# Two graph layers on eight cores: mean-centring moved into weight 0 and the residual, a new order of the last slabs, and loads into the room of the column sums

### Which function is being tuned?

```python
h = relu(layernorm(x))                      # over the 128 features, eps 1e-5
a = adj + I
d = rsqrt(a.sum(axis=1))
x = x + (d[:, None] * a * d[None, :]) @ (h @ W0) + b0
h = relu(layernorm(x))
w = where(adj < 1, exp(-(1/adj - 1)**2 / 0.5), 0)
x = x + w @ (h @ W1 + B1)
```

### Which lines change?

1. **Centring.** Weight 0 gets its row means subtracted, and they are kept as a 129th column, so that the support is centred over the features and carries its mean beside it. The projections go to PSUM in trios of tiles (3 x 129 columns) in five banks, and the centred tokens use two banks in turn. The residual (x + b0 scaled, plus support) is centred too: VectorE adds the bias (GpSimd did), gets the sums over features with `accum_out`, and subtracts the mean. `mix_out` and the seven products of `centre1` for slabs 0 to 6 are gone: ReLU and Square read the finished bank. For the own slab the mean takes the place of feature 0, and two products with fixed matrices turn it back (`turn_own`, and one in `whole_own`).
2. **Order.** The slabs are finished in the order 0, 1, 2, 3, 4, 7, 5, 6; `layer1` takes 0 to 5, then 7, then 6. The pipeline's lags are 1 (variance), 2 (W1) and 3 (layer 1) instead of 2, 3 and 5.
3. **Room.** The column sums' buffer (6 cells) now lies behind the 89 slots as slots 89 to 94; a load may go there once the row whose columns it held is folded.
4. **Layout constants.** AGAIN, OWN_LOAD, EDGE_TILES, DEGREE_AT, HEADS, ACC_EARLY and the times in `place()` are other numbers. The cells loaded again for group 13 are 2 instead of 7, with one each for groups 10 and 12.

```diff
-SLOTS = 89
+BASE = 89
+SLOTS = BASE + (STEPS - 2) // STEP_T
-AGAIN = {13: 7, STEPS: STEPS, STEPS + 1: STEPS}
-OWN_LOAD = [7, 8, 9, 10, 11, 11, 11, 13]
-EDGE_TILES = {8: 2, 9: 2, 10: 6, 11: 4, 12: 2, 13: 4, 15: 2, 16: 2, 17: 2, 18: 4, 19: 2}
+AGAIN = {10: 1, 12: 1, 13: 2, STEPS: STEPS, STEPS + 1: STEPS}
+OWN_LOAD = [7, 8, 9, 10, 11, 12, 13, 13]
+EDGE_TILES = {8: 4, 9: 2, 10: 6, 11: 4, 12: 2, 13: 2, 14: 2, 16: 4, 17: 2, 19: 4}
-HEADS = [(1, 4), (1, 2), (3, 1), (4, 0), (1, 3), ...
+HEADS = [(3, 4), (2, 0), (3, 1), (4, 4), (1, 3), ...
+PROJECT_LAG, LAYER1_LAG, RESIDUAL_LEAD = 2, 3, 1
+ORDER = [0, 1, 2, 3, 4, OTHER, 5, 6]
...
+        if slot >= BASE and n <= row_end[last_group(slot)]:
+            return False
...
+                if load.over_sums >= 0:
+                    sp.wait_ge(row_folded, sum(folds(n) for n in range(load.over_sums + 1)))
...
-                    last = pe.matmul(bank[j % OTHER][:, tile_cols(t)], relu[j % 2][:, tile_cols(t)], weight[0][:, :],
-                                     start=True, stop=True)
-                last.then_inc(projected, 1)
+                    k = j * SLAB_T + t
+                    if k % TRIO == 0 and k // TRIO >= TRIO_BANKS:
+                        pe.wait_ge(support_raw, k // TRIO - TRIO_BANKS + 1)
+                    pe.matmul(trio_out(k), relu[j % 2][:, tile_cols(t)], weight[0][:, :], start=True, stop=True)\
+                      .then_inc(projected, 1)
...
-            def centre1(j):
-                pe.wait_ge(mixed_out, j + 1)
-                pe.matmul(bank[j][:, :], centre[:, :], mixed_own if j == OTHER else mixed[j % 2],
-                          start=True, stop=True).then_inc(centred1, 1)
+            def turn_own():
+                pe.wait_ge(made, 16)
+                pe.wait_ge(mixed_out, 1)
+                pe.matmul(bank[OTHER][:, :], from_rest_centred[:, :], mixed_own, start=True, stop=True).then_inc(centred1, 1)
...
-            LAGS = ((finish, 0), (centre1, 1), (spread_out, 2), (project1, 3), (layer1, 5))
+            for n in range(SLABS):
+                finish(n)
+                for stage, lag in ((spread_out, 1), (project1, PROJECT_LAG), (layer1, LAYER1_LAG)):
+                    if n >= lag:
                         stage(n - lag)
+                if ORDER[n] == OTHER:
+                    turn_own()
+            spread_out(SLABS - 1)
+            project1(SLABS - 2)
...
+            whole_own()
+            project1(SLABS - 1)
+            for n in range(SLABS - 3, SLABS):
+                layer1(n)
...
+            def residual(n):
+                j, tokens = ORDER[n], xb[n % XB]
...
+                dve.tensor_tensor(tokens, tokens, bias[0][:, :].unsqueeze(1).to_broadcast([P, SLAB_T, D]), ALU.add).then_inc(biased, 1)
+                dve.wait_ge(biased, n + 1)
                 for t in range(SLAB_T):
...
+                    last = dve.scalar_tensor_tensor(tokens[:, t, :], tokens[:, t, :], droot[:, k:k + 1], support[:, k, 0:D],
+                                                    ALU.mult, ALU.add, accum_out=token_sum[:, t:t + 1])
+                last.then_inc(residual_scaled, 1)
+                dve.wait_ge(residual_scaled, n + 1)
+                dve.tensor_scalar(token_mean[:, :], token_sum[:, :], 1.0 / D, None, ALU.mult).then_inc(mean_ready, 1)
...
+                dve.tensor_tensor(residual_own[:, :, 0:D] if j == OTHER else tokens, tokens,
+                                  token_mean[:, :].unsqueeze(2).to_broadcast([P, SLAB_T, D]), ALU.subtract)\
+                   .then_inc(residual_ready, 1)
...
-            LAGS = ((residual, -2), (var_out, 2), (refine_rstd, 2), (give_message, 3))
+            LAGS = ((residual, -RESIDUAL_LEAD), (var_out, 1), (give_message, PROJECT_LAG), (refine_rstd, 1))
```

More of the change, by code:

```diff
@@ L43 @@
 RECIPS = 3
+TRIO = 3
+TRIO_BANKS = 5
+TRIOS = (TILES + TRIO - 1) // TRIO
 XB = 3
@@ L84, in __init__ @@
         self.kind, self.cells = kind, cells
-        self.slots, self.after, self.over, self.over_tokens = [], 0, -1, False
+        self.slots, self.after, self.over, self.over_tokens, self.over_sums = [], 0, -1, False, -1
 def order_of_loads():
@@ L123, in order_of_products @@
     work += [("own", s) for s in sorted(set(OWN_PRODUCT)) if s >= STEPS]
-    for j in range(OTHER):
-        work += [("cells", g, (2 * j, 2 * j + 1)) for g in range(STEPS, PAIRS)]
+    for j in ORDER:
+        if j != OTHER:
+            work += [("cells", g, (2 * j, 2 * j + 1)) for g in range(STEPS, PAIRS)]
     return work
@@ L213, in free_at @@
         last = use[slot]
-        product = product_end[last] if last >= 0 else TOKENS_END if slot >= XT0 else 0
+        product = product_end[last] if last >= 0 else TOKENS_END if XT0 <= slot < BASE else 0
+        if slot >= BASE:
+            product = max(product, done[row_end[last_group(slot)]][1] + SUM_TIME)
         return product if holder[slot] is None else max(product, sum_end[holder[slot]])
@@ L244, in place @@
         while cells:
-            ratings, free = [rated(c, load.kind, n) for c in cells], [0 if use[x] >= len(product_end) else free_at(x) for x in range(SLOTS)]
+            ratings = [rated(c, load.kind, n) for c in cells]
+            free = [0 if all(r[x] is None for r in ratings) else free_at(x) for x in range(SLOTS)]
             options = {m: best_slots(cells[:m], ratings, free) for m in range(len(cells), 0, -1)}
@@ L255, in place @@
             part.over = max((holder[x] for x in slots if holder[x] is not None), default=-1)
-            part.over_tokens = any(holder[x] is None and x >= XT0 for x in slots)
+            part.over_tokens = any(holder[x] is None and XT0 <= x < BASE for x in slots)
+            part.over_sums = max(map(last_group, slots))
             loads.append(part)
@@ L316, in graph_layers @@
         rstd1 = rstd0
+        flat = store[:, :, :, :].rearrange("p s a w -> p (s a w)")
+        col_sum = flat[:, BASE * CELL:SLOTS * CELL]
         relu = [col_sum[:, n * SLAB:(n + 1) * SLAB] for n in range(2)]
         square = [col_sum[:, (2 + n) * SLAB:(3 + n) * SLAB] for n in range(2)]
-        mixed = [col_sum[:, (4 + n) * SLAB:(5 + n) * SLAB] for n in range(2)]
+        residual_own = col_sum[:, 4 * SLAB:4 * SLAB + SLAB_T * (D + 1)].rearrange("p (t f) -> p t f", f=D + 1)
         mixed_own = own_sum[:, :]
@@ L516, in cell_products @@
                             half = slice(r % 2 * W, r % 2 * W + W)
-                            last = pe.matmul(bank[j][:, half], support[:, k, :], store[:, slot, a, :],
+                            last = pe.matmul(bank[j][:, half], support[:, k, 0:D], store[:, slot, a, :],
                                              start=first and n == 0, stop=False, skip_group_check=True)
@@ L530, in own_pieces @@
                     for k in range(p * PIECE_K, (p + 1) * PIECE_K):
-                        last = pe.matmul(bank[OTHER][:, :], support[:, k, :], own[:, k, :], start=k == pieces[0] * PIECE_K,
+                        last = pe.matmul(bank[OTHER][:, :], support[:, k, 1:D + 1], own[:, k, :], start=k == pieces[0] * PIECE_K,
                                          stop=k == (pieces[-1] + 1) * PIECE_K - 1)
@@ L568, in spread_out, with project1 @@
+            def spread_out(n):
+                j = ORDER[n]
+                pe.wait_ge(squared1, n + 1)
                 for t in range(SLAB_T):
-                    last = pe.matmul(bank[j][:, t:t + 1], square[j % 2][:, tile_cols(t)], share[:, :], start=True, stop=True)
+                    last = pe.matmul(bank[j][:, t:t + 1], square[n % 2][:, tile_cols(t)], share[:, :], start=True, stop=True)
                 last.then_inc(spread1, 1)
-            def project1(j):
-                if j == 0:
+            def project1(n):
+                j = ORDER[n]
+                if n == 0:
@@ L585, in layer1, with whole_own @@
                     pe.wait_ge(weighed, k // EDGE_T + 1)
-                    last = pe.matmul(bank[0][:, :], message[:, k, :], own[:, k, :], start=k == 0, stop=k == TILES - 1)
-                if j == SLABS - 1:
+                    last = pe.matmul(bank[0][:, :], message[:, k, :], own[:, k, :], start=n == 0 and t == 0,
+                                     stop=n == SLABS - 1 and t == SLAB_T - 1)
+                if n == SLABS - 1:
                     last.then_inc(layer1_done, 1)
-            pe.wait_ge(support_ready, STEPS + 1)
-            LAGS = ((finish, 0), (centre1, 1), (spread_out, 2), (project1, 3), (layer1, 5))
[L592 to L599, removed]
-                        stage(n - lag)
+            def whole_own():
+                pe.wait_ge(diag_ready, 1)
+                pe.wait_ge(message_ready, max(PLACE[1], PLACE[2]) + 1)
+                pe.matmul(bank[1][:, :], ones[:, :], diag, start=True, stop=True).then_inc(dbc_ready, 1)
+                pe.matmul(bank[2][:, :], from_rest[:, :], mixed_own, start=True, stop=True).then_inc(x1_turned, 1)
+            pe.wait_ge(support_ready, STEPS + 1)
+            for n in range(SLABS):
+                finish(n)
```

(113 more changed lines are left out.)

109 lines of the change are left out of this document (60 added, 49 removed).

### What does the profiler show before the change?

One profiled execution on the slowest core, in us unless ns is written; L12 is line 12 of the kernel. 1 busy time (PEld: TensorE's weight loads), 2 busy tenths in 40 slices (PEclk: granted clock), 3 DMA queues, 4 the chain that ended last, 5 costly groups with the idle time before them and its releaser, 6 DMA issues.

```text
span 364.5 us, 4623 instructions; the slowest of 8 cores (355.4 to 364.5 us)
## 1 busy us (share of the span) xinstructions
PE 324.6 (89%) x1124; PEld 190.6 (52%) x1124; DVE 238.6 (65%) x370; ACT 157.0 (43%) x359; POOL 14.3 (4%) x20
## 2 busy tenths in 40 slices
PE   4991497948799799999999999799998999999996
PEld 2881243525365364655557475446654567566642
DVE  0389857868687788669879983899203758734330
ACT  3433030300312303303055579348849896999100
POOL 1000000000000000000000000000040413000000
PEclk9997579987899699999999999699999999999999
DMA  6999999999999998989598697898950121000000
GB/s 181 335 316 349 339 329 349 339 331 337 330 348 343 322 333 267 310 259 338 179 282 242 168 291 252 235 314 238 283 201 0 58 59 30 2 1 0 3 0 29
DMA packets 22649, 81.30 MB, mean 223 GB/s; under 512 B 2400, under 2 KB 2912, under 8 KB 17504
## 3 DMA queue, kind: packets, MB, share of 16 engines
q1 hardware_dynamic: 21616, 79.96, 68.4%
q10 hardware_dynamic: 1008, 1.05, 0.9%
HBM read 80.74 MB, written 0.26 MB: 222 GB/s over the span
## 4 chain that ended last, share of the span: by engine, by line
PE 46%; DMA 29%; ACT 8%; DVE 7%; issue 6%; SPq 4%; DVEq 0%; ACTq 0%
DMA store<-adj_cells 29%; PE bank L512 22%; PE bank L517 8%; PE bank L586 7%; PE bank L531 4%; DVE row_part L778 2%; SPq L429 2%; DVE store L834 2%; ACT store L663 2%; ACT store L660 1%; PE bank L577 1%; PE bank L494 1%; SPq L409 1%; PE bank L563 1%; DVE row_part L788 1%
## 5 line engine op out<-in xcount | busy, mean ns | idle before, releaser
L512 PE MATMUL bank<-store,support 128*128 128x512 f32 x320 | 153.0, 622 | 5.2 <-ACT support L649 2.9
L512 PEld LDWEIGHTS bank<-store,support 128*128 128x128 f32 x320 | 62.3, 199 | 72.7 <-issue 71.7
L517 PE MATMUL bank<-store,support 128*128 128x256 f32 x256 | 65.0, 403 | 11.6 <-DMA store<-adj_cells 6.6
L517 PEld LDWEIGHTS bank<-store,support 128*128 128x128 f32 x256 | 51.7, 204 | 29.8 <-issue 23.4
L778 DVE TENSOR_TENSOR row_part<-row_part,store 128x1024 f32<-128x1024 f32 x42 | 51.4, 1224 | 19.7 <-DMA store<-adj_cells 17.0
L623 ACT ACTIVATE degree<-bank 128x2 f32<-128x2 f32 (+1 forms) x15 | 2.6, 172 | 134.0 <-PE bank L494 129.9
L531 PE MATMUL bank<-store,support 128*128 128x512 f32 x64 | 28.8, 593 | 1.5 <-ACT support L649 1.5
L586 PE MATMUL bank<-store 128*128 128x512 f32 x64 | 28.5, 592 | 0.0
L840 DVE TENSOR_TENSOR store<-store 128x1024 f32<-128x1024 f32 x16 | 19.2, 1222 | 13.4 <-ACT store L665 13.4
L734 POOL TENSOR_TENSOR store<-store,bias 128x512 f32<-128x512 f32 x8 | 12.9, 1616 | 294.4 <-DMA store<-x_tiles 294.3
L827 DVE TENSOR_TENSOR col_sum<-col_sum,store 128x256 f32<-128x256 f32 (+3 forms) x30 | 22.4, 746 | 3.1
(11 more groups left out here) (80 smaller groups left out, 300.0 us busy)
## 6 DMA issues: line engine op xcount, KB each, us to landing
store<-adj_cells SPq DMA_DIRECT2D x33, 1024.0 KB, 23.7
store<-adj_cells SPq DMA_DIRECT2D x57, 256.0 KB, 10.7
store<-adj_cells SPq DMA_DIRECT2D x23, 512.0 KB, 11.8
store<-adj_own SPq DMA_DIRECT2D x8, 1024.0 KB, 8.5
store<-adj_cells SPq DMA_DIRECT2D x8, 768.0 KB, 12.9
store<-x_turned SPq DMA_DIRECT2D x8, 256.0 KB, 6.2
store<-x_tiles SPq DMA_DIRECT2D x5, 256.0 KB, 2.7
store<-x_tiles ACTq DMA_DIRECT2D x3, 256.0 KB, 11.1
```

What stands on the lines that cost most here:

```text
L512: last = pe.matmul(bank[j][:, :].rearrange("p (h w) -> p h w", w=W), support[:, k, :], cut, start=first, stop=False, skip_group_check=True)
L517: last = pe.matmul(bank[j][:, half], support[:, k, :], store[:, slot, a, :], start=first and n == 0, stop=False, skip_group_check=True)
```

### How fast was the old version?

| | before |
|---|---|
| time, median of 2 runs | 363.83 us (363.27 to 364.38) |
| profiled execution: its own time | 366.07 us |
| its span on the slowest core (core 3) | 364.5 us; the other cores 355.4 to 362.1 us |
| mean granted TensorE clock, core 3 | 0.944 of full |
| TensorE busy | 324.6 us (89%) |
| VectorE busy | 238.6 us (65%) |
| ScalarE busy | 157.0 us (43%) |
| GpSimd busy | 14.3 us (4%) |
| DMA packets | 81.30 MB, mean 223 GB/s |

### What happened to the run time?

Faster: a run takes 1.5% less time than it did.

The changed kernel takes 358.57 us (median of 11 runs, 357.63 to 360.55) against 363.81 us (10 runs, 363.06 to 367.05). The ratio is 0.9852, 95% interval 0.9826 to 0.9878: 1.5% faster, within the 2% band.

The account below looks back on a forecast made before the run. TensorE was taken to bound the kernel from about 100 us on, with supply limiting it earlier. 363.8 - 5.2 (centring products) - 2.5 (early idleness) + 1 (waits) = 357.1, say 357 us, 8 times in 10 between 351 and 362.5 us.

Parts of the forecast that it names:

- The product's work that leaves TensorE: Last stretch: seven centring products go, one comes for turning the own slab back; 6 x 0.86 = 5.2 us less.
- What comes back as waits: Last stretch: with shorter lags a slab can wait for its message or its residual; 1 us charged.
- 378 ns for a scaling: Last stretch, VectorE: the time taken for each of the four scalings beside a slab's new work.
- VectorE's added work, 1.5 us a slab: Last stretch: bias add, mean and subtraction for each slab, estimated at 1.5 us more; should fit, VectorE busy 9.74 of 15 us.
- The middle: Before the last stretch: three fewer repeated cells and later room recover perhaps a third of 7 us idle; 2.5 us taken.
- The way to the other side: From 33 to 100 us: new load order feeds TensorE worse, 20 us idle grow by half; 10 us more, 367 us.

### Why was the prediction right in the whole and wrong in its parts?

**The time and its main cause.** 357 us were forecast, in a range of 351 to 362.5 us; 358.57 us were measured. The cause of most of the 5.2 us is not the one that the forecast put first. With the centring, the new order of the last slabs and the new times of the edge weights alone, in the old layout without the six late slots, the kernel took 362.83 us (ratio 0.9947, 1.9 us of 363.8). The other layout numbers, added to that, took it to 356.84 us (0.9794): 0.0153 of the time, 5.6 us, and this is the main cause of the gain. The six late slots then gave 2.1 us back (0.9852). No run has the new numbers without the centring, so the 5.6 us are shown for the new tail only.

**The product's work that leaves TensorE: right.** The forecast had TensorE as the limit from about 100 us on, and 6 x 0.86 = 5.2 us of centring products leaving its last stretch, from the last degree sums on. On core 3 TensorE's busy time in that stretch fell from 91.9 to 87.1 us, 4.8 us, and the one new product took the forecast 0.86 us.

**What comes back as waits: mis-sized.** The forecast charged 1 us, so 4.2 us net; on every core the last stretch fell by 2.6 us, from 94.0 to 91.4 us. The waits of TensorE there, without the 1.5 us for the support that both kernels have, went from 0.6 to 2.8 us: 2.2 us came back. That these waits are the missing time is shown: with VectorE's first residual queued ahead of the last own sum (the add of the own slab's last products) the stretch was 89.0 us on every core, 5.0 us shorter than before the change, and the kernel took 355.88 us. The place was named (VectorE has more work for a slab and the lags are shorter), but the size came from a busy share. VectorE was busy 9.74 of 15 us before the change; what counted was that the first residual stood behind an own sum and a diagonal in a queue that runs in order, and that the own sum waits for a product of TensorE. The kernel before had the same order, but there the residual was through 2.8 us after the own sum's start (core 3), 0.4 us ahead of TensorE; with 1.9 us more work it is through after 4.7 us. The Trainium skill's page "PSUM — Partial Sum Buffer", section "Engine vs sequencer instructions", says that VectorE's and ScalarE's queues are strict FIFO; the trace agrees, with 1.6 us at the residual here and 4.1 us at the own slab's copy in a run with the old times of the edge weights. The forecast's 378 ns for a scaling was a mean lifted by one record of 991 ns; the others took 339 to 352 ns. Its estimate of VectorE's added work, 1.5 us a slab, was near those 1.9 us.

**A part that the forecast left out: the times of the edge weights.** They look like tuning, and they decide whether the shorter pipeline pays. With the old ones, and the old layout, the last stretch took 95.6 to 97.9 us, longer than before the change: ScalarE was still at the edge weights when TensorE wanted the own slab's copy (a wait of 2.4 or 4.1 us on every core, and on one of them a clock of 0.87 in the 10 us around it). The new ones alone brought it to 91.4 us and the kernel from 367.09 to 362.83 us.

**The middle: the sum was near by luck, its reason failed.** The forecast took 2.5 us for three fewer repeated cells and the later room in the store together, as a third of 7 us of idle time from 100 us on. The last degree sums started 3.2 us earlier on the mean core (263.3 to 260.1 us), and by the medians the middle gave 5.2 - 2.6 = 2.6 us. But the room (the six late slots), counted as a help, costs: closed to loads, the kernel took 356.84 us instead of 358.57, and in the old layout 367.09 instead of 371.25 us. A larger gain by the layout numbers and this loss happened to leave what was forecast. The whole of the middle's gain is the layout's, 262.4 to 258.0 us on the mean core without the slots. Of these 4.4 us, 2.5 us are waits of TensorE from 200 us on, which went from 2.5 us on the mean core to none on any; 1.5 us are busy time, at a higher granted clock (0.98 to 1.00 from 200 us on, 0.81 to 0.85 from 33 to 100 us); 0.4 us are other idle time.

The gain can't be given to one number. In the kernel with all new numbers and the slots closed, setting the repeated cells and own pieces back alone gave 366.83 us, the order of loads and the places of the degree sums alone 378.13 us, both worse than setting all back; later own pieces alone made the old layout slower (364.89 us). What the plan buys is that rows 11 to 13 are folded (their cells summed by VectorE) before TensorE, which takes its work in a fixed order, comes to their degree sums. Before, six of the eight cores waited there from 200 us on (5.4 us in all on core 0); with all new numbers no core does. Row 13 was late with the old own pieces because VectorE's queue held 8.3 us of own-piece sums ahead of its fold instead of 2.8 us, and not because its cells came late: on one core they had landed 5.7 us before VectorE took them up.

**The way to the other side did not come.** It was feared that TensorE's 20 us idle from 33 to 100 us would grow. Its busy time there is 47.16 us in both kernels on the slowest core, and the granted clock rose from 0.81 to 0.86. That rise goes with the order of loads and the places of the degree sums: 0.85 to 0.86 on the mean core wherever they are new, 0.80 to 0.82 wherever they are old, in eleven kernels.

**What stays open**: why the six late slots cost 2 to 4 us, and what the new layout numbers would give the kernel before.

### What carries over to other kernels?

Work that leaves the limiting engine is worth its full time only if what that engine waits for comes as much earlier: look at what stands ahead of it in each in-order queue, not at busy shares. When an order of work is shortened, the times of side work that shares an engine with it (here the edge weights) must be laid out anew in the same step. Tuning numbers in a diff are a change of their own, to be priced and tried apart from the headline: here they were worth more than it, and as a set, not one by one.

### What did the runs show of the hardware?

- A wait of TensorE can cost more than itself. With the old repeated cells and own pieces TensorE waited 2.3 to 4.3 us on each core ahead of the degree sums of row 13. On six cores the granted clock then fell, to a mean of 0.88 or 0.92 up to the next degree sums, and that stretch took 21.2 to 22.2 us instead of the 19.4 us without a wait. On the other two, after waits of 2.8 and 3.0 us, the clock stayed at 1.00 and the stretch took 19.5 us, so the length of the wait alone does not tell.
- `accum_out` on VectorE shows as a record of its own, 82 ns for each scaling of a 128 x 128 tile, but it runs beside the next scaling: with it the scalings start 274 ns apart, without it 263 ns (median, core 3).
- One scaling on VectorE that ran beside GpSimd's bias add took 991 ns; the other 31 of the kernel before took 339 to 352 ns.
